# Moving the residual copy of the third layer from ScalarE to GpSimd in a six-layer graph network

**Profile.** One profiled execution on the slowest core, in us unless ns is written; L12 is line 12 of the kernel. 1 busy time (PEld: TensorE's weight loads), 2 busy tenths in 40 slices (PEclk: granted clock), 3 DMA queues, 4 the chain that ended last, 5 costly groups with the idle time before them and its releaser, 6 DMA issues.

```text
span 2550.9 us, 49011 instructions
## 1 busy us (share of the span) xinstructions
PE 2291.0 (90%) x11146; PEld 1858.1 (73%) x11147; DVE 1665.6 (65%) x3227; ACT 1198.8 (47%) x2510; POOL 1017.4 (40%) x1215
## 2 busy tenths in 40 slices
PE   3336899899999999989899899999999999999998
PEld 2235677678787887766788688888788888877786
DVE  9867787567998777888677644444444445655454
ACT  2444454445565555889777633333333333112222
POOL 0674655555643320584654310311301310464533
PEclk9857999899999999999999999999999999999999
DMA  7484664443755543999889775644755553796653
GB/s 244 174 280 153 164 172 133 112 156 104 202 164 155 145 156 96 231 292 272 219 203 236 192 203 161 154 137 132 193 169 171 141 147 120 255 294 191 175 162 107
DMA packets 215598, 456.80 MB, mean 179 GB/s; under 512 B 29919, under 2 KB 31575, under 8 KB 210402
## 3 DMA queue, kind: packets, MB, share of 16 engines
q1 hardware_dynamic: 153042, 310.02, 36.1%
q0 software_dynamic: 62480, 145.96, 25.8%
HBM read 287.44 MB, written 168.92 MB: 179 GB/s over the span
## 4 chain that ended last, share of the span: by engine, by line
PE 57%; DVE 12%; issue 11%; DMA 6%; POOL 5%; ACT 4%; POOLq 2%; DVEq 1%; ACTq 0%; SPq 0%
PE bank L1125 16%; PE bank L1127 16%; PE bank L1126 16%; PE bank L1091 5%; PE bank L1117 3%; DMA X<-h 2%; DVE work L1798 2%; DVE mvb L1446 1%; DVE work L1803 1%; DVE work L1840 1%; DVE xlo L1787 1%; POOL X L664 1%; ACT work L1296 1%; DMA nrow<-node_tab,tstage 1%; DMA X<-in_x 1%
## 5 line engine op out<-in xcount | busy, mean ns | idle before, releaser
L1267 ACT CAST xhi<-bank 128x512 fp32r<-128x512 f32 x480 | 281.6, 587 | 693.4 <-PE bank L1091 690.6
L1840 DVE TENSOR_TENSOR work<-bank,bias 128x512 f32<-128x512 f32 x480 | 331.0, 690 | 374.3 <-PE bank L1127 369.2
L1787 DVE TENSOR_TENSOR xlo<-bank,xhi 128x512 fp32r<-128x512 f32 x480 | 329.7, 687 | 192.9 <-ACT xhi L1267 192.6
L705 POOL DMA_INDIRECT G<-h,stage_i x192 | 205.5, 1070 | 619.7 <-DVE V L1901 549.1
L1125 PE MATMUL bank<-W,xhi 128*128 128x512 f32 x960 | 407.0, 424 | 20.3 <-DVE xlo L1787 20.3
L1126 PE MATMUL bank<-W,xhi 128*128 128x512 f32 x960 | 384.9, 401 | 0.0
L1127 PE MATMUL bank<-W,xlo 128*128 128x512 f32 x960 | 384.6, 401 | 0.0
L1091 PE MATMUL bank<-ident,X 128*128 128x128 f32 x1920 | 292.2, 275 | 51.4 <-DMA X<-h,gstage 19.3
L1091 PEld LDWEIGHTS bank<-ident,X 128*128 128x128 f32 x1920 | 236.3, 141 | 132.3 <-issue 46.4
L1342 ACT CAST vhi<-bank 128x512 fp32r<-128x512 f32 x192 | 112.7, 587 | 433.1 <-PE bank L1117 433.1
L1125 PE MATMUL bank<-wspare,xhi 128*128 128x512 f32 x640 | 265.4, 415 | 8.2 <-DVE xlo L1787 8.2
(11 more groups left out here) (290 smaller groups left out, 4690.8 us busy)
## 6 DMA issues: line engine op xcount, KB each, us to landing
h<-OUT SPq DMA_DIRECT2D x400, 256.0 KB
X<-h SPq DMA_DIRECT2D x400, 256.0 KB, 4.0
x<-Y SPq DMA_DIRECT2D x80, 256.0 KB
XR<-x SPq DMA_DIRECT2D x80, 256.0 KB, 2.8
X<-in_x SPq DMA_DIRECT2D x10, 1024.0 KB, 7.0
XR<-in_x SPq DMA_DIRECT2D x10, 1024.0 KB
h<-G SPq DMA_DIRECT2D x10, 1024.0 KB, 4.9
h<-OUT SPq DMA_DIRECT2D x10, 1024.0 KB, 4.8
```

The source lines that it names most:

```text
L705: pool.indirect_dma_start(out=G[:, j, :], out_offset=None, in_=H[l], in_offset=bass.IndirectOffsetOnAxis(ap=stage_i[:, j:j + 1], axis=0)). ...
L1267: nc.scalar.copy(xhi[:, j % 2, :, :].rearrange("p c k -> p (c k)"), psT[j % 2][:, :]).then_inc(xhi_ready, 1)
L1787: v.tensor_tensor(xlo[:, j % 2, :, :].rearrange("p c k -> p (c k)"), psT[j % 2][:, :], xhi[:, j % 2, :, :].bitcast(F32).rearrange("p c k - ...
L1840: v.tensor_tensor(HB[:, j % 2, :], psH[j % 2][:, :], bias[:, l, :], ALU.add).then_inc(hb_ready, 1)
```

**Timings so far.**

| what | value |
|---|---|
| median of 3 runs | 2548.52 us |
| the profiled execution, time | 2552.8 us |
| its span | 2550.9 us |
| PE, DVE, ACT, POOL busy | 90%, 65%, 47%, 40% |
| granted TensorE clock, mean | 0.965 of full speed |
| ACT copy XR<-X (L1274) | 0.622 us, 240 times in three layers |
| POOL gather into XR (L871) | 80 times, 1602 ns mean |

**Computes.**

```python
h = relu(layernorm(x)); x_first = x
for i in range(3):                       # layers 1 to 3, mean over neighbours
    x_in = h
    agg = segment_sum(h[src], tgt) * inv_cnt
    h = agg @ W_l[i].T + h @ W_r[i].T + b[i]
    h = relu((h - mean(h)) * rsqrt(var(h) + eps) * ln_g[i] + ln_b[i]) + x_in
x = x_first + h                          # the third layer's output gets the input rows added
h = relu(layernorm(x))
for l in range(3):                       # layers 4 to 6
    neigh = segment_sum(h[src], dst) * inv_deg
    h = h @ Ws_self[l] + neigh @ Ws_neigh[l] + bs[l]
    if l != 2: h = relu(h)
return x + h
```

**Change tried.** In the third layer ScalarE no longer copies X[j] into XR[j] after it has written xhi. GpSimd does it, in front of its adding gather into the same buffer, once X[j] has landed and VectorE has consumed the XR[j] of four tiles before. SyncE, which reuses X[j], waits for xhi and for GpSimd's copy in place of ScalarE's. The first two layers are as they were.

```diff
@@ semaphores
+        xr_copied = sem("xr_copied")
@@ load_tile (SyncE)
-                if (l - 1 if isinstance(q, int) and q == 0 else l) < LA:
+                before = l - 1 if isinstance(q, int) and q == 0 else l
+                if before < LA - 1:
                     wait_alone(sp, xr_ready, n + 1)
+                elif before == LA - 1:
+                    wait_alone(sp, xhi_ready, n + 1 - QUAD)
+                    wait_alone(sp, xr_copied, n + 1 - QUAD - (LA - 1) * NT)
                 else:
                     wait_alone(sp, xhi_ready, n + 1 - QUAD)
@@ gather_x_again (GpSimd)
-                wait_alone(pool, xr_ready, (LA - 1) * NT + n + 1 + XR_CREDIT)
+                wait_alone(pool, x1_ready, n + 1)
+                wait_alone(pool, x_loaded[j], 16 * ((LA - 2) * NQ + q) + 16)
+                nc.gpsimd.tensor_copy(XR[:, j, :], X[:, j, :, :].rearrange("p c k -> p (c k)")).then_inc(xr_copied, 1)
                 wait_alone(pool, y_staged, n + 1)
+                wait_alone(pool, xr_copied, n + 1)
                 pool.indirect_dma_start(
                     out=XR[:, j, :], out_offset=None, in_=x,
@@ split (ScalarE)
-                if l < LA:
-                    if l < LA - 1:
-                        act.wait_ge(out_ready, n + 1)
-                    else:
-                        act.wait_ge(out_ready, l * NT + j + 1)
-                        act.wait_ge(x1_ready, QUAD * q + j + 1)
+                if l < LA - 1:
+                    act.wait_ge(out_ready, n + 1)
                     nc.scalar.copy(XR[:, j, :], X[:, j, :, :].rearrange("p c k -> p (c k)")).then_inc(xr_ready, 1)
```

**Forecast.** The prediction took GpSimd as full in twelve light tiles and TensorE as setting the pace in the heavy ones. Its terms, 11 + 3 - 4 + 1 = 11 us slower, gave 2559 us, between 2547 and 2573; slower 0.68.

**After the run.** The kernel now needs 0.92% more time.

The kernel after the change takes 2570.42 us (median of 4 runs, 2569.02 to 2575.27) against 2548.16 us (4 runs): 1.0092 times as long, with a 95% interval of 1.0075 to 1.011, about 22 us. In the profiled executions the spans are 2550.9 and 2567.3 us, and from VectorE's first write of Y in the third layer to its last it is 407.10 us before (1029.75 to 1436.85) and 425.58 us after (1029.05 to 1454.63): 18.5 us more, as much as the two spans differ by and a little over. The loss lies in this layer.

What follows compares the result with a forecast made beforehand.

Steps and rivals of the forecast that it cites:

- "has room": Heavy tiles of the third layer: GpSimd busy 73.27 of 160 us, so its order of gathers is delayed only a little.
- "1 us lost": Heavy tiles of the third layer: the little delay to GpSimd's order of gathers costs 1 us.
- the twelve light tiles with second neighbours lose 11 us: Third layer, twelve light tiles where GpSimd has no room: period 5.4 us where it averages 4.5, 11 us lost.
- the four in front 3: Third layer, the four light tiles before those twelve, with a first-neighbour gather: about 3 us lost.
- 5.4 us from gather to gather: Twelve light tiles with second neighbours: GpSimd's period becomes 5.4 us where it averages 4.5.
- 14 us were forecast: Light tiles with gathers ahead: 11 us lost in the twelve with second neighbours and about 3 in the four in front.
- the other light tiles keep their pace: Third layer, the other 32 light tiles: they stay at about 3.8 us each, with no loss.
- ScalarE's relief gives 4 us back: Third layer: ScalarE reaches the output sooner, the next X load goes out sooner; 4 us back of TensorE's 17.1 us waits.
- 1.2 us with its wait: GpSimd's queue, per tile: the copy of 512 columns with its wait, taken from 0.46 to 1.46 us by columns.

**Why the prediction had the direction right and the size wrong.**

The forecast was 2559 us, 11 us slower, in a range up to 2573 us; the measured 2570.42 us are 22 us slower, by the ratio 1.0092 (1.0075 to 1.011). The main cause is the time that the copy takes in GpSimd's queue, with the wait of the gather behind it, at the two places where that queue also gathers neighbours for later tiles. The forecast named this cause, and the runs show it: with the copy taken out of GpSimd's queue and nothing in its place the kernel took 0.9976 of the time before, with one column in place of 512 1.0007, and with five copies of one column, which hold the queue and move next to no data, 1.0097, the whole loss. With the same copy set one gather earlier, so that no gather stands waiting for it, the kernel took 1.0038. What was wrong is where it costs and how much.

The third layer in five stretches, by the start of VectorE's write of Y, tile by tile, one profiled execution each. The column "before" is the time of the kernel before, the others how much longer each kernel took than it, in us. They are the kernel after the change; the same without GpSimd's copy, with a copy of one column, with five copies of one column, and with the copy one gather earlier in GpSimd's queue; with ScalarE copying in the light tiles and GpSimd in the heavy ones only; and with ScalarE made to copy into a spare tile besides. The profiled execution with the earlier copy was the slowest of its eight (2570.84 us, median 2563.94).

| tiles | before | after | no copy | one column | five small | copy earlier | GpSimd in heavy only | after, with ScalarE's spare copy |
|---|---|---|---|---|---|---|---|---|
| 1 to 19, light | 69.92 | +3.02 | -0.16 | -0.12 | +0.48 | +4.07 | +0.08 | +3.13 |
| 19 to 34, light, gathers ahead | 68.25 | +5.96 | +0.06 | -0.07 | +13.57 | +0.05 | +0.70 | +5.96 |
| 34 to 49, light and the first heavy | 69.09 | +0.91 | -0.66 | -0.62 | -0.60 | +2.39 | -0.52 | +0.35 |
| 49 to 58, heavy, second neighbours | 62.66 | +8.28 | -2.04 | +4.71 | +11.93 | +4.69 | +7.65 | +5.71 |
| 58 to 80, heavy | 137.18 | +0.31 | -0.07 | -0.17 | +1.78 | -0.04 | +0.32 | -0.23 |
| sum | 407.10 | +18.48 | -2.87 | +3.73 | +27.16 | +11.16 | +8.23 | +14.92 |

- **The step that failed: in the heavy tiles GpSimd "has room", and only "1 us lost".** It was read from GpSimd's busy share between 1280 and 1440 us (73.27 of 160 us), which lies for the most part behind the place that costs. The nine intervals between tiles 49 and 58 ran from 1237 to 1300 us; GpSimd was busy 38.97 of 62.66 us there, as it gathers second neighbours for the tiles to come, and 59.17 of 137.18 us after them. These nine lost 8.3 us, 0.92 each. There the chain runs through GpSimd: gather, copy of indices, adding gather, then the signal that VectorE waits for before it writes V, the scaled sum of neighbours that TensorE multiplies next. Between 1240 and 1300 us VectorE waited for these signals for 7.8 us before and 20.1 us after. With the copy on GpSimd in the heavy tiles alone, the kernel took 1.0037 of the time before (1.0024 to 1.0051), and the nine intervals lost 7.65 us.
- **A second cost that the forecast put at nothing: TensorE's clock after the stall.** Of the 8.3 us, 5.5 are TensorE idle and 2.75 are TensorE busy for longer with the same work (61.53 against 58.78 us), at a mean granted clock of 0.95 instead of 1.00. It stood for more than 4 of the 5 us from 1285 to 1290 us, behind a wait of 6.8 us for GpSimd's signal, and had a clock of 0.50 in the next five. Without any copy the clock there stayed at 1.00 and TensorE was busy 58.91 us; with one column it was 0.95 and 62.11 us, most of the 4.71 us that this kernel lost there.
- **Forecast: the twelve light tiles with second neighbours lose 11 us, the four in front 3.** The mechanism and the period were right: 5.4 us from gather to gather were forecast in place of a mean of 4.5, and the twelve intervals have 5.36 us on average in place of 4.55. GpSimd's thirty-third gather into XR came 14.8 us later than before (1163.95 against 1149.15 us), 13.2 of it since the seventeenth. But the Y of that tile came only 7.5 us later (1171.73 against 1164.25): GpSimd had been 15.1 us ahead of VectorE there and was 7.8 us ahead after. The lead paid for half; 14 us were forecast and 6.0 measured. The other kernels agree: between the same two gathers, one column made the queue 7.0 us longer and these tiles lost nothing (-0.07 us), while five small copies made it 18.0 us longer, with the lead at the seventeenth gather already down from 13.1 to 9.0 us, and they lost 13.6. That less was lost here than forecast hid part of the miss in the heavy tiles; this is luck and not foresight.
- **Forecast: the other light tiles keep their pace, and ScalarE's relief gives 4 us back.** Neither held. The first 18 intervals, where VectorE sets the pace, lost 3.0 us (next point). TensorE waited 17.5 us for X, after 17.1. Without any copy, the light tiles took what they took before (-0.16, +0.06, -0.66 us), and giving ScalarE a spare copy of the same size showed no change (1.0081 against 1.0092, with overlapping intervals). No gain from ScalarE's relief shows.
- **A cost that was not in the sum: VectorE beside GpSimd's data.** Where VectorE sets the pace, at 3.88 us a tile, the copy of 512 columns cost 3.0 us in 18 intervals, and the five small copies, which are longer in the queue but move next to no data, 0.5 us. In this layer the mean of VectorE's scale went from 744 to 828 ns, of its shift from 689 to 734 and of its write of Y from 687 to 714; they read both operands from SBUF. The adding of the bias (691 and 690 ns) and xlo (685 and 681), which read one from a PSUM bank, stayed. The Trainium skill's GPSIMD Engine Reference, section Specifications, says that GpSimd's SBUF interfaces are shared with VectorE, with contention where a VectorE instruction has two SBUF inputs; these rows agree. The same in the next stretch, tiles 34 to 49: 0.9 us. Together 3 to 4 of 18.5 us.
- **The price of the copy.** Forecast were 1.2 us with its wait. The trace has 0.62 us for the copy, and 0.79 us to the gather behind it where 0.16 had stood: 1.25 us. The wait could be read before the change: a gather in the heavy tiles stood 0.81 us behind the copy of its indices, at 1232.05 us. The mean period grew by 0.8 us only; before, GpSimd had also waited for ScalarE's copies there (14.5 us from 1085 to 1165 us). Taking the 0.79 away, by setting the copy one gather earlier in the queue, brought the mean period down to 4.95 us, the loss of tiles 19 to 34 to nothing and the total to 1.0038 (1.0022 to 1.0054). Where VectorE sets the pace this kernel lost 1 and 1.5 us more than the one after the change, in one execution.

So of the 18.5 us in the pair of profiles, 14.2 (5.96 + 8.28) fall at the two places where GpSimd gathers ahead, 2.75 of them by way of TensorE's clock, and 3 to 4 are VectorE's stretched operations. In the forecast's terms: 14 became 6.0, 4 back became nothing, 1 became 8.3, and some 4 stood in no term. How much of the 8.3 the copy's traffic adds is not shown: one column and the earlier copy lost the same there (4.71 and 4.69 us). That the copy is cheap in itself is beside the point: up to about one column's worth the light tiles had room (-0.07 us with it), the heavy ones did not (4.71 us with it, -2.04 without).

What stays open: the medians differ by 22 us and the two profiled executions by 16 in time (2552.8 us, 4.6 above the median before, and 2569.02, 1.4 below the median after); the parts above add up for the profiles alone. Without any copy the kernel took 6 us less than before, of which its profile has 2.9 in this layer, 2.0 of them in the nine heavy intervals; where the rest went is not shown. And with ScalarE's spare copy the nine heavy intervals lost 5.7 us instead of 8.3, in one execution; no run says why.

**What to carry to other kernels.**

Cost a new instruction on a half-idle engine at the places where its queue is in the path, not by its share of a long stretch beside them: here GpSimd was 46% busy in the stretch that was read and 62% in the nine intervals that lost 0.9 us each. Count the wait between an instruction and its dependant on the same engine with it (0.79 us, more than the 0.62 us copy), and put other instructions of that engine between the two. What an engine is ahead by pays first, so a longer period turns into lost time only once that lead is used up. And where a longer queue makes TensorE stand, look at its granted clock behind the stall: a third of the heavy tiles' loss was there.

**What the hardware showed that I had not expected.**

- GpSimd's small instructions are not free: five copies of one column made the mean period of the twelve light tiles 5.62 us, one copy of 512 columns 5.36.
- A copy on GpSimd and the gather that waits for it stand 0.79 us apart, whether the copy has 512 columns or one.
- VectorE's scale took 734 ns at least and up to 1181 ns between 1018 and 1220 us, while GpSimd's copies ran; before it took 740 to 749. A multiply of a single column by another, both in SBUF, took 0.18 us at most before and with the copy cut to one column, and up to 0.79 us after the change, in 11 of 75 records over 0.3 us. The Trainium skill's SBUF — State Buffer, section SBUF: two separate sides, says that the ports which VectorE and GpSimd share are locked for a whole instruction and that the other engine waits; stretches of 447 and 610 ns, no more than the 0.62 us of one copy, fit that.
- TensorE's granted clock was 0.50 of full speed in the 5 us behind a stall in which it had been busy for 0.73 of 5 us, and 1.00 in these tiles before the change.
- The records of GpSimd's copy of 512 columns are 0.61 to 2.73 us long, and many begin while the record in front is still open: the distance to the next instruction tells more than the length.
